# The order of the first transfers and matmuls, and the number of unread matmuls at the experts, in a fused adaLN layer

### What is the reference?

```python
mod = (silu(c) @ wmod).reshape(8, 6, 1, 256)
sa, ca, ga, sb, cb, gb = (mod[:, i] for i in range(6))
ga, gb = (sign(g) * maximum(abs(g), 0.25) for g in (ga, gb))
h = layernorm(x) * (1 + ca) + sa                 # x: 8 x 256 x 256
# attention: 16 heads, q and k of 128, two v and two z of 128 for each head
qkv, z = conv4(h @ W_qkv.T), h @ W_z.T
beta = sigmoid(h @ W_b.T)
decay = exp(-softplus(h @ W_a.T + dt_bias) * exp(A_log))
for t in range(256):                             # for each head
    delta = (v_t - k_t @ state) * beta_t
    state = state * decay_t + outer(k_t, delta)
    o_t = q_t @ state
x = x + ga * ((rmsnorm(o) * norm_w * silu(z)) @ W_out.T)
h = layernorm(x) * (1 + cb) + sb
w, idx = gate(sigmoid(h @ gate_w.T))             # best 2 of 4 groups, then best 4 experts
x = x + gb * (sum_e w_e * ((silu(h @ W1_e.T) * (h @ W3_e.T)) @ W2_e.T) + shared(h))
```

### What does the change do?

At the start the second block of modulation weights (the scale's) and the two small vectors of the decays (alog, dtb) are issued from ScalarE's queue and no longer from SyncE's. TensorE turns x between the two modulations, with one unread matmul before and one after it, and 3 unread matmuls in place of 5 follow. ScalarE makes the keys' high part ahead of exp(alog); VectorE keeps the shift ahead of the scale and handles the rate after h. At the experts 9 and 5 unread matmuls take the place of 14 and 7, and the combination is turned after up projection 8 in place of 7.

```diff
--- before.py
+++ after.py
@@ -304,13 +304,9 @@
                 sp.dma_start(of(WO, n)[:].rearrange("p b v n -> p (b v n)"), ins["wo"][n]).then_inc(of(wo_loaded, n), 16)
 
             sp.dma_start(cT[:], ins["cT"]).then_inc(c_in, 16)
-            for w in (0, 1):
-                sp.dma_start(wmod[:, w], ins["wmod"][w]).then_inc(wmod_in[w], 16)
-                if w == 0:
-                    sp.dma_start(k.ident[:], ins["ident"]).then_inc(ident_in, 16)
+            sp.dma_start(wmod[:, 0], ins["wmod"][0]).then_inc(wmod_in[0], 16)
+            sp.dma_start(k.ident[:], ins["ident"]).then_inc(ident_in, 16)
             sp.dma_start(W[0][:, 0:FIRST_COLS], ins["wh"][0, :, 0:FIRST_COLS]).then_inc(keys_in, 16)
-            sp.dma_start(k.alog[:], ins["alog"]).then_inc(alog_in, 16)
-            sp.dma_start(k.dtb[:], ins["dtb"]).then_inc(ab_in, 16)
             sp.dma_start(k.wab[:], ins["wab"]).then_inc(ab_in, 16)
             sp.dma_start(W[0][:, FIRST_COLS:], ins["wh"][0, :, FIRST_COLS:]).then_inc(w_loaded[0], 16)
             sp.dma_start(k.dsel[:], ins["dsel"]).then_inc(dsel_in, 16)
@@ -582,9 +578,11 @@
             pe.wait_ge(zeroed, 1)
             keep_busy(10)
             modulate_first(0)
+            keep_busy(1, "k", 0)
+            turn_x()
+            keep_busy(1, "k", 0)
             modulate_first(1)
-            turn_x()
-            keep_busy(5, "k", 0)
+            keep_busy(3, "k", 0)
             project_decays()
             project(0, "k", 0)
             project(0, "k", 1)
@@ -1109,13 +1107,16 @@
                 act.preload_act_table_set(SILU_SET)
 
             act.dma_start(k.x[:], ins["x"]).then_inc(x_in, 16)
+            act.dma_start(wmod[:, 1], ins["wmod"][1]).then_inc(wmod_in[1], 16)
             act.preload_act_table_set(SILU_SET)
+            act.dma_start(k.alog[:], ins["alog"]).then_inc(alog_in, 16)
+            act.dma_start(k.dtb[:], ins["dtb"]).then_inc(ab_in, 16)
             act.wait_ge(c_in, 16)
             act.activation(k.scT[:], cT[:], ACT.Silu).then_inc(c_silu, 1)
             act.preload_act_table_set(EXP_LN_SET)
+            first_high_part("k")
             act.wait_ge(alog_in, 16)
             act.activation(rate[:], k.alog[:], ACT.Exp).then_inc(rate_read, 1)
-            first_high_part("k")
             act.wait_ge(shift_kept, 1)
             act.wait_ge(scale_kept, 1)
             for f in range(KH):
@@ -1747,10 +1748,10 @@
             for j in range(CHUNKS):
                 dve.bn_stats(ln1.stats[:, j, :], k.x[:, j, :]).then_inc(stats_done, 1)
             ln1.standardise(dve, k, stats_done, moments_done, var_done, rstd_done, xn_done)
+            keep_shift()
+            keep_scale()
+            take_h()
             keep_rate()
-            keep_scale()
-            keep_shift()
-            take_h()
             time_steps()
             convolve(0, "k", 1)
             accumulate_decays()
@@ -2036,7 +2037,7 @@
 
     ALU, ACT, AX, fp32, fp32r, bf16 = k.ALU, k.ACT, k.AX, k.fp32, k.fp32r, k.bf16
     per = EXPERTS // GROUPS
-    UP_BANKS, HALVES, SPLITS, SCALED, AHEAD, BACK = 4, 12, 4, 4, 11, 7
+    UP_BANKS, HALVES, SPLITS, SCALED, AHEAD, BACK = 4, 12, 4, 4, 11, 8
     with ExitStack() as ctx:
         def sb(nm, shape, dt=fp32):
             return ctx.enter_context(nc.sbuf_tensor(nm, shape, dt))
@@ -2192,7 +2193,7 @@
                     pe.matmul(ps[:, 3, :], k.ident16[:], k.N[LEVELS[-1]][:, 0:4, :].rearrange("p q n -> p (q n)"),
                               start=True, stop=True)
 
-            keep_busy(14)
+            keep_busy(9)
             pe.wait_ge(xn_done, 1)
             for f in range(KH):
                 for j in range(CHUNKS):
@@ -2208,7 +2209,7 @@
                                          k.gate[:, h, :], start=(h == 0), stop=(h == KH - 1))
                 last.then_inc(logits_done, 1)
 
-            keep_busy(7)
+            keep_busy(5)
             pe.wait_ge(hh_done, KH)
             for s in range(AHEAD):
                 up(s)
```

### What does the profiler show before the change?

How to read it: one execution, slowest core, us unless ns; L and a number is a source line. 1 busy time by engine, 2 the same in 40 slices (tenths; PEclk the granted TensorE clock), 3 DMA queues, 4 the chain that set the end, 5 groups by cost and what they waited for, 6 DMA issues and landing times. The chain is left out here.

```text
span 371.9 us, 9278 instructions; the slowest of 8 cores (369.5 to 371.9 us)
## 1 busy us (share of the span) xinstructions
PE 355.1 (95%) x3424; PEld 312.4 (84%) x3424; DVE 298.1 (80%) x625; ACT 259.6 (70%) x702; POOL 208.4 (56%) x186
## 2 busy tenths in 40 slices
PE   6988899998999999999999999999999999999995
PEld 3555768888989999999999999999878758899994
DVE  3398989989997997998799799787746367969975
ACT  2572777797788978887887797869764426397563
POOL 0148566547637855683674594376031226499974
PEclk9699999999999999999999999999999999999998
DMA  7980040220040060032015005400641029900000
GB/s 171 314 275 1 4 170 2 81 94 4 3 171 2 2 229 4 2 110 119 2 50 182 2 2 132 157 2 3 193 150 56 2 41 290 334 18 0 2 3 28
DMA packets 9548, 31.63 MB, mean 85 GB/s; under 512 B 2016, under 2 KB 2752, under 8 KB 8352
## 3 DMA queue, kind: packets, MB, share of 16 engines
q1 hardware_dynamic: 9216, 30.52, 26.0%
q10 hardware_dynamic: 288, 0.52, 0.4%
HBM read 30.78 MB, written 0.26 MB: 83 GB/s over the span
## 5 line engine op out<-in xcount | busy, mean ns | idle before, releaser
L1376 POOL TENSOR_TENSOR Wl<-W,Wh 128x512 fp32r<-128x512 f32 x48 | 61.6, 1292 | 69.7 <-ACT Wh L973 53.6
L1028 ACT ACTIVATE XZ<-ps 128x512 f16<-128x512 f32 x80 | 46.3, 605 | 15.6 <-PE ps L480 15.4
L403 PE MATMUL ps<-hh,Wh 128*128 128x256 f32 x192 | 54.7, 307 | 1.7 <-DVE PT L1563 0.6
L1384 POOL TENSOR_TENSOR U<-Araw,ident 128x512 f16<-128x512 f32 (+1 forms) x32 | 41.5, 1305 | 22.9 <-DVE Araw L1555 22.8
L404 PE MATMUL ps<-hh,Wl 128*128 128x256 f32 x192 | 49.9, 282 | 0.0
L1582 DVE TENSOR_TENSOR N<-ps,mlev 128x256 f16<-128x256 f32 x96 | 37.8, 415 | 7.4 <-PE ps L467 7.2
L1513 DVE SCALAR_TENSOR_TENSOR rawv<-ps,W,rawv 128x255 f32<-128x255 f32 (+2 forms) x96 | 41.6, 474 | 0.8
L403 PEld LDWEIGHTS ps<-hh,Wh 128*128 128x128 f32 x192 | 36.3, 189 | 5.1 <-issue 3.5
L408 PE MATMUL ps<-hl,Wh 128*128 128x256 f32 x192 | 38.5, 282 | 0.0
L1036 ACT ACTIVATE Y<-ps 128x512 f32<-128x512 f32 x48 | 28.8, 600 | 11.7 <-PE ps L498 9.9
L404 PEld LDWEIGHTS ps<-hh,Wl 128*128 128x128 f32 x192 | 36.6, 190 | 0.0
(11 more groups left out here) (221 smaller groups left out, 1020.6 us busy)
## 6 DMA issues: line engine op xcount, KB each, us to landing
W<-in_wh SPq DMA_DIRECT2D x7, 1552.0 KB, 8.0
F_rest<-in_fw SPq DMA_DIRECT2D x16, 384.0 KB, 11.0
WO<-in_wo SPq DMA_DIRECT2D x8, 512.0 KB, 4.1
W<-in_fw SPq DMA_DIRECT2D x8, 384.0 KB, 6.1
N<-in_ident SPq DMA_DIRECT2D x6, 256.0 KB, 9.6
W<-in_wh SPq DMA_DIRECT2D x1, 1280.0 KB, 9.5
late<-in_wmod_rest SPq DMA_DIRECT2D x1, 1024.0 KB, 6.8
On<-in_wmod SPq DMA_DIRECT2D x2, 256.0 KB, 5.5
```

The source lines that it names most:

```text
L403: pe.matmul(out, Wh[s][:, b, h, :], k.hh[:, h, :], start=(h == 0), stop=False)
L1028: ins = act.activation(both, bank(step).rearrange("p (w j b) -> p w j b", w=2, b=b), ACT.Copy)
L1376: pool.tensor_tensor(Wl[s][:], projection_weights(n, step), Wh[s][:].bitcast(fp32), ALU.subtract) \
L1384: pool.tensor_tensor(out[:, 4 * c:4 * c + 4, :], Araw[:, c].rearrange("p b v t -> p (b v) t"), k.ident[:].unsqueeze(1).broadcast_to([P, 4, ...
```

### How long did it take before?

| | |
|---|---|
| device time, median of 3 | 373.57 us (373.21 to 395.19) |
| profiled execution | 373.77 us; span of its slowest core 371.9 us |
| spans of the 8 cores | 369.5 to 371.9 us |
| granted TensorE clock, mean by core | 0.988 to 0.997 |
| PE, DVE, ACT, POOL busy | 355.1, 298.1, 259.6, 208.4 us |
| x standardised (first norm) | 7.10 us |
| second block of modulation weights waited for until | 8.53 us |
| first matmul of the experts phase | 303.06 us |

### What was predicted before the run?

TensorE was taken as nearly full except in the first 15 us and at the experts' entry. Gains of 1.6 and 1.0 less 0.1 made 2.5 us, from 373.57 to about 371.0 us, range 369.3 to 373.6.

### Did it help?

About level: a run takes 0.28% more time than it did.

| | before | changed |
|---|---|---|
| median device time | 373.37 us | 374.55 us |
| ratio, 95% interval | | 1.0028 [1.0019, 1.0037] |
| profiled execution / span of its slowest core | 373.77 / 371.9 us | 374.42 / 372.6 us |
| PE, DVE, ACT, POOL busy | 355.1, 298.1, 259.6, 208.4 us | 354.8, 294.8, 259.7, 208.1 us |

The kernel became 1.0 us slower (0.0028 x 373.4): small, but the interval of the ratio leaves out 1, and it lies on the other side of the forecast. The profile shows a loss at the start, a gain at the entry of the experts and a second loss after the routing.

What follows compares the result with a forecast made beforehand.

Steps and rivals of the forecast that it cites:

- the overlap of the two transfers: At the start: the scale's block, on a queue of its own, should land about 1 us sooner.
- A queue of its own brings the scale's block 1 us sooner: At the start: the scale's block of modulation weights, issued from its own queue, should land about 1 us sooner.
- The turn of x in the wait brings hT 1.2 us earlier: At the start: the transposes of x fill the second modulation's DMA wait, so hT comes about 1.2 us earlier.
- The decays' projection starts 1.6 us earlier: Before the first projection: with three unread matmuls costing 1.40 instead of 2.34 us, the decays' projection comes about 1.6 us earlier.
- If the clock does not fall, it is over 2 us: At the start: the decays' projection gains over 2 us, not about 1.6, if TensorE's clock does not fall.
- A gain at the start passes to the end: Between the start and the experts' entry TensorE is nearly full, so a gain at the start should pass through.
- Fewer unread matmuls at the experts bring 1.0 us: Experts' entry: nine unread matmuls take 1.1 us less, five cover the next wait; first expert tile 1.0 us earlier.
- Turning the combination later costs about 0.1, at most 0.5 us: After the routing: the turn moves behind the ninth tile's half gate, losing 0 to 0.5 us at the first weighing.
- The way that the prediction named as the strongest to the other side: Blocks compete for DMA engines, first modulation about 1 us later, keys late before hh, weighing 1.5 us later; 374.5 us.

### Why the prediction of a gain was wrong at the start, and what became of the gain at the experts

The main cause of the slowdown is TensorE's clock at the start. The second block of modulation weights, given a queue of its own, delayed the first, so that TensorE sat idle for up to 2.23 us ahead of its first real work. The clock then fell to 1.2 GHz: three cores ran the first modulation slowly (1.44 to 1.84 us against about 1.0), seven the second (1.71 against 0.95), and all eight the decays' projection (1.76 to 1.94 against 1.05). With four more unread matmuls ahead of the first modulation, nothing else touched, the kernel went from 1.0028 to 0.9963 of the kernel before, 2.4 us. At the experts, the later turn of the combination used up what the fewer unread matmuls gained, so nothing there made up for the start: on the slowest core it took 68.8 us from the experts' first matmul to the end before and 68.9 after. Times of different kernels are compared by their ratios to the kernel before, which was timed beside each of them and took 373.0 to 373.6 us.

The step that failed is the first one, the overlap of the two transfers: the move was taken to bring the second block forward at no cost, and it held up the first block and the identity.

**A queue of its own brings the scale's block 1 us sooner.** Missed. It landed at 8.1 in place of 8.5 us, the shift's block, which is needed first, at 7.0 in place of 6.0, and the identity, which the turn of x needs, at 8.5 in place of 6.1. Before the change the windows from 6 to 10 us show a DMA share of 0.94 and 1.05, so from 6 us on a second queue had little free bandwidth to use. From 5 to 7 the share was 0.59 in the changed kernel, with both blocks on the way, so full DMA engines alone don't explain the delay; how the two blocks shared them is not shown. That the move made the delay is shown: with the block put back on SyncE's queue the first modulation started at 5.29 us by the median of the cores, not 6.43, and the kernel took 373.52 us, 0.9999 of the kernel before. The Trainium skill, in "DMA: Bandwidth & Descriptors", section "Issuing engines are not separate DMA queues", says that transfers from any issuing engine end on the same 16 DMA engines and interleave there. The trace agrees as far as it goes: one block lost 1.0 us and the other won 0.4.

**The turn of x in the wait brings hT 1.2 us earlier.** Missed: hh, made from the same inputs, started 1.0 us later, at 11.21 by the median against 10.20. The sum took the wait as a gap to fill. But once the first modulation starts 1.2 us late, that gap is gone: on the slowest core the second block was in at 8.1 us, and its modulation had to queue behind the turn, which itself waited for the identity until 8.6, and an unread matmul on either side of it. By the median of the cores it began at 9.2 and took 1.71 us at half pace. With the order of before and the transfers as changed the kernel took 373.24 us, 0.9989. With only the two unread matmuls left out it took 373.84 us, 1.0012.

**The decays' projection starts 1.6 us earlier.** Missed: 0.13 us earlier on the slowest core, 0.3 later by the median. Three unread matmuls ahead of it in place of five did take them off the path, since h was the later of the two; h itself was what came late.

**If the clock does not fall, it is over 2 us.** The condition was the right one, but its other branch was priced wrongly: half pace was taken as a given for the short chain that the rows showed, not as something that the change could lengthen. On the slowest core the clock averaged 0.57 of full from 16 to 18 us, where it had been back at 1.00. So the keys' projection also ran at half pace: 2.67 us from its first matmul to the unread ones behind it, against 1.53. On this core that is the whole loss: at its start the keys' projection was still 0.07 us ahead of the kernel before, at its end 1.07 behind. Before the change this projection took 1.53 or 1.54 us on all eight cores, after it 1.72 to 2.73 on six. In the run with four more unread matmuls, where the clock held, the decays' projection started 1.0 us earlier than before the change (11.18 against 12.18 by the median) and the queries' 1.5 (16.80 against 18.26). So the direction of the step was right under its condition, and its size smaller than the 2 us, with the late first block still in it. The Trainium skill, in "TensorE: Matmul & The Clock Gate", Part 1, says that the low rate is the default and that activity is what releases it. The trace is in line with it: the clock fell behind the wait, and stayed up on seven cores of eight with four more unread matmuls ahead. A wait is not the only way to the low clock, though: two cores of the kernel before ran the first modulation in 1.71 us without having waited for the block.

**A gain at the start passes to the end.** Right: from the start of the queries' projection to the first matmul of the experts it was 283.2 us on the slowest core before and 283.0 after. It held for the loss as well.

**Fewer unread matmuls at the experts bring 1.0 us.** Right up to the turn of the combination: from the experts' first matmul to the turn of the standardised x it took 2.05 us where it took 3.02, on all cores. Alone in the kernel before, the cut gave 372.67 us, 0.9973, which is 1.0 us; but in that profile four cores were granted 0.81 of the clock in the up projections and kept nothing of it to their end, so the time by itself doesn't prove the size.

**Turning the combination later costs about 0.1, at most 0.5 us.** The mechanism was right and the size too small: the ninth tile waited for its half gate, and the turn moved behind it, so the weighing waited too. From the finished combination to the first weighing it took 7.12 us and not 6.32, 0.8 more, on all eight cores. With the turn put back the kernel took 374.15 us, 1.0011. By the two ratios that is 0.6, with intervals that overlap; the trace gives the size: on the six cores that kept the full clock, the way from the experts' first matmul to the first weighing shrank from 27.7 to 26.9 us.

By the timed ratios the sum is +1.4 for the start, -1.0 for the unread matmuls and +0.6 for the turn: +1.0 us, where -1.6, -1.0 and +0.1 were put down. These shares are rough, as some cores were granted 0.81 of the clock at the experts in the kernel with the turn put back and in the one with only the unread matmuls cut. The two profiles at full clock there put it otherwise: from the experts' first matmul to the end 68.8 us before and 68.9 after on the slowest core, so about nothing for the unread matmuls and the turn together, and +0.7 for the start. Of the 1.0 us by time, 0.3 has no place in these profiles.

The way that the prediction named as the strongest to the other side was a competing block with a late first modulation, late keys and a weighing 1.5 us later, with 374.5 us. Its first part is what happened: the first modulation came 1.2 us late by the median. But the keys' high part was ready at 10.41, ahead of the scale, the later turn cost 0.8, and the clock, which made most of the loss, wasn't in it. That it comes so near to 374.55 is in part luck.

What stays open is why the cores differ. The kernel with only the unread matmuls of the experts cut has the same code up to there as the kernel before, yet its latest core entered the experts at 302.21 us in its profile, against 303.06. The new orders of ScalarE and VectorE at the start were in no run undone. On one core of the changed kernel TensorE waited only 0.29 us for the first block and the first modulation still took 1.84 us, at half pace. So points of single cores scatter by almost a microsecond; that the start lost and what gave it back rest on the timed ratios, and the two sizes at the experts on stretches that agree on all cores at the same clock.

### What carries over to other kernels?

A transfer that moves to another issuing queue can hold up what used to land ahead of it, here by 1.0 us for a block and 2.4 for the identity on the slowest core; ask first which of them is needed first. Before filling or shortening the waits of a start-up chain, find where TensorE idles before its first real work and price the chain at both clock levels. In this kernel unread matmuls paid in the wait that comes before the chain and cost inside the chain, where at the low clock each took about 0.43 us and not 0.21. And a gain ahead of a wait is kept only if what ends that wait moves too: here the later turn gave back 0.8 of 0.97.

### What did the runs show of the hardware that was not expected?

The clock's fall cost more than the wait ahead of it: four more unread matmuls, which start the first modulation 0.4 us later by the median, saved 2.4 us of the total.

The record of the granted clock and the pace can disagree. On core 4 of the changed kernel the record says 1.00 in every window from 5 to 18 us, while three unread matmuls took 1.44 us and the decays' projection 1.94, the same as on cores recorded at 0.50. The durations of equal matmuls were the safer sign.

A granted clock of 0.81 appeared in the experts' up projections, on cores 2 and 3 with the turn put back, and on all four cores of one die with the unread matmuls alone cut. It cost more than the whole gain of the cut unread matmuls: from the experts' first matmul to the end it took 69.0 to 69.5 us on these six cores, 67.9 to 68.1 on the others of the two kernels. In none of the profiles with the later turn, 40 cores in five kernels, was it seen between 310 and 340 us, nor on the 8 cores before. The Trainium skill, in "TensorE: Matmul & The Clock Gate", describes in Part 1 a current limiter that takes a die to 13/16, which is 0.81, when three or more of its cores run dense matmuls. The value agrees, and so does the die in one of the two profiles; in the other only two of its cores were at 0.81, and in the six other profiles none was, though all eight cores ran the same up projections. Whether the pause of 0.99 us that the later turn brings keeps the clock up was not tried, and the mean clocks of the timed runs rather speak against it: with the scale's block put back and the later turn still in, eight of twelve had a core with a mean granted clock of 0.980 to 0.982. No core of the changed kernel was below 0.986, though it ran longer at 1.2 GHz at the start.
